# Tile 2's v table in two parts, tile 3's exponential ahead of its sines, and GpSimd's two additions behind the gates

## What was changed

Three edits. VectorE's v table of tile 2 is split: the two products stay where the table was, and the sum comes after the last low parts of the base weights. ScalarE computes tile 3's exponential ahead of its sines and of the high part of tile 0's gated values. GpSimd adds the bias first and waits for the gates of the same tile before it; the subtraction of the mean comes second and, from tile 1 on, waits for the v factors of the tile three later. The result waits for the last of the two.

```diff
@@ -233,6 +233,10 @@
         def by_pair(v):
 
             return v[:, :, :].rearrange("p a (g x) -> p g a x", g=G)
+
+        def second_of(t):
+
+            return v_second if not later(t, 2) else tmp[:, :].rearrange("p (h a c) -> p h a c", h=HT, a=NA)
 
         def turned_of(t):
 
@@ -902,9 +906,9 @@
             act.wait_ge(lorb_in, 16)
             act.activation(lb_hi[:, :], lb_raw[:, :], ACT.Copy).then_inc(lorb_hi, 1)
             k_high(2)
+            exponentials(3)
             sines(3)
             gated_high(0)
-            exponentials(3)
             h2_deviation(1, 1)
 
             steps(act, step)
@@ -1021,12 +1025,16 @@
             pool.tensor_tensor(lb_lo[:, :], lb_raw[:, :], lb_hi[:, :].bitcast(F), ALU.subtract).then_inc(lorb_lo, 1)
 
             def add_bias(t, par):
+
                 pool.wait_ge(h2t_ready, t + 1)
                 pool.wait_ge(h2_dev, t + 1)
+                pool.wait_ge(hw_ready, t + 1)
+                pool.tensor_tensor(h2[par][:, :], h2[par][:, :], bias[:, :], ALU.add).then_inc(bias_added, 1)
+                if later(t, 1) and real(t + 3):
+                    pool.wait_ge(v_chain, t * 4 + 15)
+                pool.wait_ge(bias_added, t + 1)
                 pool.tensor_tensor(h2[par][:, :], h2[par][:, :], st2[:, par, 1:2].to_broadcast([P, L]), ALU.subtract)\
                     .then_inc(mean_added, 1)
-                pool.wait_ge(mean_added, t + 1)
-                pool.tensor_tensor(h2[par][:, :], h2[par][:, :], bias[:, :], ALU.add).then_inc(bias_added, 1)
 
             def step(t, par):
                 add_bias(t - 1, 1 - par)
@@ -1186,7 +1194,7 @@
                 dve.tensor_tensor(u12[:, 0], t1[:, 0], t2[:, 1], ALU.add)
                 dve.tensor_tensor(u12[:, 1], t1[:, 1], t2[:, 0], ALU.subtract).then_inc(v_chain, 1)
 
-            def table_v(t):
+            def v_products(t):
 
                 def w(r):
                     rows = xps[:, r * P:(r + 1) * P].rearrange("p (h c) -> p h c", c=C)
@@ -1195,7 +1203,7 @@
                 def u(i):
                     return u12[:, i].unsqueeze(3).to_broadcast([P, HT, NA, C])
 
-                second = v_second if not later(t, 2) else tmp[:, :].rearrange("p (h a c) -> p h a c", h=HT, a=NA)
+                second = second_of(t)
                 dve.wait_ge(w_ready, t + 1)
                 if later(t, 1):
                     dve.wait_ge(kt_ready, t)
@@ -1207,8 +1215,14 @@
                 dve.wait_ge(v_chain, t * 4 + 3)
                 dve.tensor_tensor(whole(v_sb), w(0), u(0), ALU.mult)
                 dve.tensor_tensor(second, w(1), u(1), ALU.mult).then_inc(v_chain, 1)
+
+            def v_sum(t):
                 dve.wait_ge(v_chain, t * 4 + 4)
-                dve.tensor_tensor(whole(v_sb), second, whole(v_sb), ALU.add).then_inc(v_ready, 1)
+                dve.tensor_tensor(whole(v_sb), second_of(t), whole(v_sb), ALU.add).then_inc(v_ready, 1)
+
+            def table_v(t):
+                v_products(t)
+                v_sum(t)
 
             def decay_b(t):
 
@@ -1298,7 +1312,7 @@
 
             def result(t, par, cols=slice(0, L)):
 
-                dve.wait_ge(bias_added, t + 1)
+                dve.wait_ge(mean_added, t + 1)
                 h = h2[par][:, cols]
                 dve.scalar_tensor_tensor(h, acc_b[:, cols], st2[:, par, 4:5], h, ALU.mult, ALU.add).then_inc(out_ready, 1)
 
@@ -1403,11 +1417,12 @@
             v_factors(2)
             wb_lows(11)
             wb_lows(12)
-            table_v(2)
+            v_products(2)
             wb_lows(13)
             h2_low(0)
             wb_lows(14)
             wb_lows(15)
+            v_sum(2)
             phases(3)
             h1_reciprocal(1)
             h2_reciprocal(0, 0)
```

## What the kernel has to compute

```python
h = K(x)                                  # state-space kernel: exp(P) tables per head, einsum over n
h = h + layernorm(h) @ (W_attn * block_mask).T
z = layernorm(h)
w = sparsemax(z @ W_router.T + b_router)  # gates
h = h + z @ W_base.T + b_base + sum_e w_e * (z @ lora_A[e]) @ lora_B[e]
```

## Where the time went without the edit

| what | us |
|---|---|
| time, three runs | 515.22, 515.29, 520.09 |
| span of the profiled execution (its own time is not listed beside it) | 518.4 |
| TensorE matmul busy | 482.8 (93%) |
| VectorE busy | 407.0 (79%) |
| ScalarE busy | 261.4 (50%) |
| GpSimd busy | 118.0 (23%) |
| share of TensorE in the chain that ended last | 89% |

### Its profile

How to read it: one execution, slowest core, us unless ns; L and a number is a source line. 1 busy time by engine, 2 the same in 40 slices (tenths; PEclk the granted TensorE clock), 3 DMA queues, 4 the chain that set the end, 5 groups by cost and what they waited for, 6 DMA issues and landing times.

```text
span 518.4 us, 7462 instructions
## 1 busy us (share of the span) xinstructions
PE 482.8 (93%) x2475; PEld 406.8 (78%) x2475; DVE 407.0 (79%) x860; ACT 261.4 (50%) x478; POOL 118.0 (23%) x107
## 2 busy tenths in 40 slices
PE   2388888989999999999999999999999999999995
PEld 1276776868888888888888888888888888888884
DVE  7999979898888888888888888888888888854241
ACT  3769894846464626363554646462636455232200
POOL 0742885530303020020303030302102030303020
PEclk9999999998999999999999999999999999999998
DMA  8995040120304031212112030403121211212011
GB/s 285 405 324 112 6 146 19 48 85 18 111 0 117 9 91 35 81 46 81 46 40 86 17 110 0 114 12 90 36 82 46 71 52 42 81 32 91 1 40 40
DMA packets 28764, 40.83 MB, mean 79 GB/s; under 512 B 10760, under 2 KB 21192, under 8 KB 28744
## 3 DMA queue, kind: packets, MB, share of 16 engines
q1 hardware_dynamic: 28368, 40.49, 25.7%
q10 hardware_dynamic: 376, 0.10, 0.1%
HBM read 23.80 MB, written 16.78 MB: 78 GB/s over the span
## 4 chain that ended last, share of the span: by engine, by line
PE 89%; ACT 4%; DVE 2%; issue 2%; POOL 1%; DMA 0%; DVEq 0%; ACTq 0%; POOLq 0%
PE acc_b L483 38%; PE acc_a L483 32%; PE turnp L467 6%; PE small L507 4%; PE turnp L476 3%; PE small L509 2%; PE acc_b L403 1%; PE acc_b L447 1%; PE acc_b L423 1%; ACT wa_hi L704 1%; PE xps L457 1%; ACT wb_hi L725 0%; DVE mask_sum L1115 0%; ACT wa_raw L699 0%; ACT x_hi L762 0%
## 5 line engine op out<-in xcount | busy, mean ns | idle before, releaser
L1026 POOL TENSOR_TENSOR h<-h,st 128x1024 f32<-128x1024 f32 x16 | 30.4, 1897 | 330.4 <-PE turnp L476 326.3
L483 PE MATMUL acc_b<-wb_hi,x_hi 128*128 128x512 f32 x256 | 84.0, 404 | 0.1
L483 PE MATMUL acc_a<-wa_hi,x_hi 128*128 128x512 f32 x256 | 82.6, 399 | 1.3 <-issue 0.8
L483 PE MATMUL acc_b<-wb_lo,x_hi 128*128 128x512 f32 x256 | 80.5, 391 | 0.0
L483 PE MATMUL acc_b<-wb_hi,x_lo 128*128 128x512 f32 x256 | 80.5, 391 | 0.0
L483 PE MATMUL acc_a<-wa_hi,x_lo 128*128 128x512 f32 x256 | 80.4, 390 | 0.0
L483 PE MATMUL acc_a<-wa_lo,x_hi 128*128 128x512 f32 x256 | 80.4, 390 | 0.0
L797 ACT ACTIVATE x_hi<-turnp 128x1024 fp32r<-128x1024 f32 x16 | 16.4, 1024 | 79.4 <-PE turnp L476 79.4
L483 PEld LDWEIGHTS acc_b<-wb_lo,x_hi 128*128 128x128 f32 x256 | 48.1, 188 | 10.4
L483 PEld LDWEIGHTS acc_b<-wb_hi,x_lo 128*128 128x128 f32 x256 | 48.1, 188 | 10.4
L483 PEld LDWEIGHTS acc_a<-wa_hi,x_lo 128*128 128x128 f32 x256 | 48.0, 188 | 10.2
(11 more groups left out here) (202 smaller groups left out, 934.0 us busy)
## 6 DMA issues: line engine op xcount, KB each, us to landing
h<-rows_out SPq DMA_DIRECT2D x16, 512.0 KB, 3.2
out<-h SPq DMA_DIRECT2D x15, 512.0 KB
rows_out<-b_sb SPq DMA_DIRECT2D x56, 128.0 KB, 2.3
mask_raw<-in_L_attn_mask SPq DMA_DIRECT2D x8, 512.0 KB, 10.0
wa_raw<-in_L_attn_weight SPq DMA_DIRECT2D x8, 512.0 KB, 10.5
wb_raw<-in_L_ffn_W_base SPq DMA_DIRECT2D x8, 512.0 KB, 14.3
rows_out<-tmp SPq DMA_DIRECT2D x8, 128.0 KB, 2.3
xn<-in_x SPq DMA_DIRECT2D x15, 64.0 KB
```

Of the source, the lines that this page charges most:

```text
L483: return pe.matmul(cols, a, rows, start=first, stop=last)
L1026: pool.tensor_tensor(h2[par][:, :], h2[par][:, :], st2[:, par, 1:2].to_broadcast([P, L]), ALU.subtract)\
```

## Timing with the edit

Run time stayed within half a per cent, up by 0.37%.

The changed kernel took 518.53 us (median of 22 executions, 517.78 to 519.47), the kernel before 515.38 (22 executions). The ratio is 1.0037 with a 95% interval of 1.0020 to 1.0055: slower. From median to median the loss is 3.15 us; one thing has to be known to read it beside the ratio: of the kernel before's 22 executions 15 took 515.2 to 515.7 us and four about 520, so that from mean to mean (516.37 and 518.54) the loss is 2.2 us. The changed kernel's times lie 1.7 to 1.9 us above their spans; by that the profile shown ahead, with its span of 518.4, is one of the four (an estimate). So the changed kernel has to be compared with a trace of a shorter execution too, which the first experiment gives.

The account below looks back on a forecast made before the run. TensorE was taken to bound the kernel, with only start-up waits to win: 515.3 + 1.1 - 2.1 - 1.7 = 512.6 us, or 513.4 with even odds of another 1.7 lost; range 511.4 to 515.5 in 8 of 10 cases.

Parts of the forecast that it names:

- The delay at tile 2: At tile 2, the moved sum meets GpSimd's next addition and delays the transposes of x: 1.1 us lost.
- The low clock behind the new gap: Behind tile 2's new TensorE gap of over 3 us, the clock may fall: 1.7 us lost, at even odds.
- Tile 3's wait: TensorE's 2.09 us wait at tile 3 goes once GpSimd's additions move behind the gates: 2.1 us won.
- The low clock at tile 3: Behind tile 3's wait, the clock of 0.69 over 5.50 us goes with the wait: 1.7 us won.
- The exponential put first: On ScalarE, it frees the v factors, which hang on the experts' end anyway; no term in the sum.

Follow-up runs that it names:

- the first experiment: The kernel before run once more with nothing edited, for a second trace: 516.16 us, span 514.4.

## Review

### Why the prediction was wrong

The main cause: tile 2's sum was moved behind the last low parts of the base weights, and the transposes of x on TensorE wait for that sum. With the move alone the kernel took 521.03 us, 5.5 over the kernel before beside it; with the move alone undone in the changed kernel it took 514.79, 0.8 under.

The kernel took 518.53 us. I forecast 513.4, within 511.4 to 515.5, by four terms: 1.1 us lost at tile 2, 2.1 won from a wait at tile 3, 1.7 won from the low clock behind it, and an even chance of a low clock at tile 2's new gap, worth 1.7. The sum started from the median, 515.3, but its waits were read from an execution of about 520.2 us (the profile's span of 518.4 and 1.8, an estimate). From 520.2 the same terms give 518.3, close to what was measured; part of that is luck, as the even chance stands for a low clock that came.

- **The delay at tile 2, forecast as 1.1 us: this step failed.** That the sum would come behind the last low parts, be held by GpSimd's next instruction and leave TensorE a gap of over 3 us held: the gap is 3.73 us. But I set it against a gap of 2.27 us that the profile before had at the same place, and called only the difference a loss. In a second trace of the kernel before (span 514.4, time 516.16 us) that gap is missing: there the sum starts at 78.49, ahead of GpSimd's addition at 78.87, and the transposes of x start right behind the base transposes. The gap came from an execution in which a transfer took 4.7 us in place of 3.7, so that the sum started at 79.49, behind the addition. From the start of the base transposes ahead of the last two groups (78.36 us in that second trace, 77.44 after the change) to the transposes of x it is 2.70 us and 6.60: 3.90 lost, not 1.1. In the profile with the gap it was 5.16 (78.27 to 83.43), so against that execution 1.44 were lost, near the forecast. Only one execution with the late transfer was traced; whether the others near 520 us went the same way was not looked at.
- **The low clock behind the new gap, given even odds and 1.7 us: it came, and cost more.** The granted clock is 0.50 over 5.58 us, that is 1.2 GHz. With seven matrix products of unused results put into the gap the clock stays at 1.00 and the loss falls from 3.15 to 1.17 us: 2.0 us. From the transposes of x to tile 3's product it is 32.21 us at the low clock and 29.55 with the gap filled, 2.66.
- **Tile 3's wait, forecast to go: it went, but it was smaller.** The sum takes 1.23 us without an addition of GpSimd beside it, and TensorE doesn't wait. In the second trace of the kernel before that wait is 1.41 us, not 2.09.
- **The low clock at tile 3, 1.7 us to win: mis-sized by the same execution.** In the second trace the clock there is 1.00, and there was nothing to win.
- **The exponential put first, given no worth of its own:** this was not tried apart from GpSimd's order. Both together, without the split, win 0.8 us.

The traces close the sum. From those base transposes to tile 4's product (141.46 and 144.38 us) it is 63.10 us before, in the second trace, and 66.94 after: 3.84 more. The gap makes 3.90 of it. The low clock's 2.66 and the waits that went cancel: tile 3's 1.41, and 1.20 around two small waits between the transposes of x and tile 3's product (without tile 3's wait 30.75 us before, against 29.55 in the kernel with the gap filled; the trace lists the two as 0.11 and 0.45). With the gap filled the whole stretch is 64.28, 1.18 more than before. The spans of the two traces differ by 2.9 only, as the changed kernel's is 0.92 ahead at the base transposes, for a reason at 31 us that is told below.

The parts don't add up: 5.5 lost alone and 0.8 won alone make 4.7, while the whole lost 3.15. Some of the difference can be read off. With the split alone tile 3's wait is 1.90 us, not 1.41, so GpSimd's new order has 0.5 more to take away there. With the sum put back TensorE waits 0.80 us for the low part of the gated values, 0.45 in the second trace of the kernel before, and the changed kernel has no such wait. What makes the rest is open.

On why VectorE's sum and an instruction of GpSimd exclude each other, the rows come first. The sum reads two operands from SBUF: alone it takes 1.23 us, and where an instruction of GpSimd came first it ends about 1.1 us after that one's end, at tile 2 and at tile 3 in every trace here. VectorE's products, one of whose operands comes from PSUM, took 1.22 us while GpSimd worked. The Trainium skill, page "SBUF — State Buffer", section "Who interferes with whom", says that a VectorE instruction with two SBUF inputs contends with a GpSimd instruction that reads SBUF, and that one with at most one does not, outside certain modes. The traces agree. The same section of the Trainium skill says that issue order decides who blocks: here GpSimd's 3.27 us in place of 2.39, when the sum came first, agrees as well.

### What to carry to other kernels

A wait in one profile is worth removing only if the common execution has it: compare the profiled span with the spread of the times first, and where they don't fit, take a second trace before counting the wait as a gain. Never take a wait read from one execution off the time of another. Before moving an instruction back, list everything that waits for it; here the low part behind the sum was relieved, which in the second trace had not held TensorE up at all, and the transposes that also wait for the sum were delayed. Where TensorE must idle for microseconds, price the clock behind the gap as well as the gap.

### What the runs showed of the hardware that was not expected

- A shift of 1.0 us in the start of VectorE's sum decides over 2 us on TensorE: at 78.49, ahead of GpSimd's addition at 78.87, it left no gap in one execution of the kernel before, and at 79.49, behind the addition at 78.80, a gap of 2.27 us in another.
- Gaps of like length had different sequels. After 2.09 us at tile 3 the granted clock was 0.69 over 5.50 us; after 1.41 and 1.90 us there and after 2.27 at tile 2 it was 1.00; after 3.73 it was 0.50 in both kernels that had that gap.
- The first product of tables, at 31 us, took 3.52 us in the profile before and 2.35 in that of the changed kernel, and all that follows moved by some 0.9 us. Its pace shows why: between 32 and 33 us TensorE worked on 6 of its matrix products in the one trace and on 11 in the other. A window shows 1.00 there in both, but the first clock record of these traces begins only at 34.2 and at 31.8 us, just where the pace goes up, so that 1.00 is no reading. About half the pace fits the lower of the clock's two levels, 1.2 GHz (inferred). In the other traces the rise came at 34.2 (the kernel before again), 34.1 (the sum put back), 33.2 (the gap filled) and 32.0 us (the split alone). What sets its moment stays open; the differences worked out above start behind it.
